# A state-space and expert kernel: the normalised input joins the shared experts' sum on TensorE instead of VectorE

**Profiler page.** How to read it: one execution, slowest core, us unless ns; L and a number is a source line. 1 busy time by engine, 2 the same in 40 slices (tenths; PEclk the granted TensorE clock), 3 DMA queues, 4 the chain that set the end, 5 groups by cost and what they waited for, 6 DMA issues and landing times.

```text
span 3316.9 us, 54521 instructions
## 1 busy us (share of the span) xinstructions
PE 2964.6 (89%) x18212; PEld 2157.9 (65%) x18212; DVE 3047.3 (92%) x3019; ACT 2740.4 (83%) x4827; POOL 2630.2 (79%) x1276
## 2 busy tenths in 40 slices
PE   7948899999999999999999999999999999989960
PEld 5636666676677667776777667776767667667640
DVE  5689999998999899999999899998999899879976
ACT  6868888888889888988888888988888888888851
POOL 1038878897889888988888788988889888878775
PEclk9979999999999999999999999999999999999985
DMA  6643322533354334433353334543353334434379
GB/s 248 249 160 122 95 83 93 174 100 106 118 168 129 107 107 148 150 112 111 118 173 117 96 121 132 160 129 106 120 164 112 109 111 151 147 120 135 99 258 355
DMA packets 188837, 465.46 MB, mean 140 GB/s; under 512 B 19757, under 2 KB 20269, under 8 KB 184339
## 3 DMA queue, kind: packets, MB, share of 16 engines
q1 hardware_dynamic: 177043, 424.29, 39.2%
q0 software_dynamic: 11520, 37.76, 3.4%
HBM read 383.32 MB, written 78.65 MB: 139 GB/s over the span
## 4 chain that ended last, share of the span: by engine, by line
PE 56%; DVE 16%; issue 10%; ACT 9%; DMA 4%; POOL 3%; SPq 1%; DVEq 0%; ACTq 0%; POOLq 0%
DVE h L1097 13%; PE hT L1320 13%; PE hT L1326 9%; PE FP L1275 7%; PE FP L1295 5%; PE hT L1342 5%; PE FP L1326 4%; ACT ch L860 4%; PE FP L1302 2%; PE FP L1289 2%; PE FP L1273 2%; POOL dbx L660 2%; PE hT L1203 2%; DVE yacc L1107 2%; PE FP L1284 2%
## 5 line engine op out<-in xcount | busy, mean ns | idle before, releaser
L660 POOL TENSOR_TENSOR dbx<-spl,bbc 128x1024 f32<-128x1024 f32 x1024 | 2400.8, 2363 | 488.1 <-DVE h L1097 401.9
L1097 DVE TENSOR_TENSOR_SCAN h<-dA,state,dbx 128x512 f32<-128x512 f32 x2048 | 2473.7, 1265 | 84.6 <-ACT dA L854 79.0
L854 ACT ACTIVATE dA<-sp,A 128x512 f32<-128x512 f32 x2048 | 1406.3, 688 | 222.7 <-DVE h L1097 217.2
L860 ACT ACTIVATE ch<-hT,cc 128x512 f32<-128x512 f32 x1536 | 1041.2, 678 | 155.6 <-PE hT L1320 69.2
L1320 PE MATMUL hT<-eye_sb,h 128*128 128x128 f32 x6144 | 941.0, 276 | 39.4 <-ACT ch L860 31.1
L1320 PEld LDWEIGHTS hT<-eye_sb,h 128*128 128x128 f32 x6144 | 727.2, 142 | 261.8 <-ACT ch L860 208.6
L1326 PEld LDWEIGHTS hT<-eye_sb,ch 128*128 128x128 f32 x4096 | 471.6, 142 | 363.8 <-ACT ch L860 187.0
L1326 PE MATMUL hT<-eye_sb,ch 128*128 128x128 f32 x4096 | 574.2, 278 | 97.0 <-ACT ch L860 96.2
L1107 DVE SCALAR_TENSOR_TENSOR yacc<-hT,cc,yacc 128x512 f32<-128x512 f32 x504 | 372.1, 738 | 59.1 <-PE hT L1320 57.7
L1342 PE MATMUL hT<-eye_sb,h 128*128 128x128 f32 x2048 | 348.2, 280 | 51.1 <-DVE h L1097 46.3
L1275 PE MATMUL FP<-wgu,xgT 128*128 128x512 f32 x640 | 319.7, 602 | 0.0
(11 more groups left out here) (207 smaller groups left out, 1979.9 us busy)
## 6 DMA issues: line engine op xcount, KB each, us to landing
bbc<-bt_scratch SPq DMA_DIRECT2D x512, 256.0 KB, 3.8
wgu<-in_ew SPq DMA_DIRECT2D x160, 512.0 KB, 3.8
wd<-in_ew SPq DMA_DIRECT2D x40, 512.0 KB, 4.0
xpw_sb<-in_ew SPq DMA_DIRECT2D x40, 512.0 KB, 3.8
y_scratch<-yo SPq DMA_DIRECT2D x80, 256.0 KB, 4.5
h<-in_x SPq DMA_DIRECT2D x8, 1024.0 KB, 8.5
spl<-u_scratch SPq DMA_DIRECT2D x32, 256.0 KB, 3.8
sp<-d_scratch SPq DMA_DIRECT2D x32, 256.0 KB, 3.6
```

What stands on the lines that cost most here:

```text
L660: pool.tensor_tensor(dbx[:, k % 2, at, :], spl[:, at, :], bbc[:, k, :].unsqueeze(1).to_broadcast([P, 2, T]), ALU.mult).then_inc(dbx_done, 1)
L854: act.activation(dA[g % 2][:], sp[:, g, :], ACT.Exp, scale=A[:, g, n % NS:n % NS + 1])\
L860: act.activation(ch[:, s - 1, :], hT[0 if s == 3 else s - 1][:], ACT.Copy, scale=cc[:, c * TS + s, q:q + 1]).then_inc(ch_done, 1)
L1097: dve.tensor_tensor_scan(h[:, n % 2, g, :], dA[g % 2][:], dbx[:, n % 2, g, :], state[:, g, begin:begin + 1], ALU.mult, ALU.add).then_inc(s ...
```

**Timings so far.**

- time, median of 3 runs: 3321.0 us (3319.9 to 3321.57)
- the profiled execution's own time: 3318.79 us
- its span in the trace: 3316.9 us
- TensorE (PE) busy: 2964.6 us, 89% of the span
- VectorE (DVE) busy: 3047.3 us, 92%
- ScalarE (ACT) busy: 2740.4 us, 83%
- GpSimd (POOL) busy: 2630.2 us, 79%
- mean granted TensorE clock: 0.964 of full speed
- chain that ended last, by engine: PE 56%, DVE 16%, issue 10%, ACT 9%, DMA 4%, POOL 3%

**Task.**

```python
xn = _layernorm(x)
s = _L0_attn_ref(xn, ...)      # h = dA * h + dt * b * xt, y = h @ c, for every token
g = _silu(_L0_ffn_ref(xn, ...))
x = x + s * g

def _L0_ffn_ref(x, ...):       # here x is xn
    routed = ...               # the top 2 of 16 experts for every token
    shared = jnp.sum(_experts_all(x, sg, sgb, sw1, sb1, sw2, sb2), axis=2)
    return x + shared + routed
```

**Modification.** TensorE adds `xn` itself: right after the bias matmul of each "sdown" turn, and in the same slot, four matmuls multiply the transposed input `x0T` (already on chip for the turns "gate" and "up") by the identity and accumulate into the bank. ScalarE copies the bank to `xn0`; VectorE's addition, the load of `xn` into `xn0` and its semaphore are gone.

```diff
-BY_DVE = ("up", "sdown", "list")
+BY_DVE = ("up", "list")
...
-            later = (q + 1, "xT"), (q + 2, "xn")
+            later = (q + 1, "xT"),
...
-            later = (2, "f"), (q + 1, "xT"), (9, "xn"), (self.end["s", TS - 1] // 3 + 2, "s")
+            later = (2, "f"), (q + 1, "xT"), (self.end["s", TS - 1] // 3 + 2, "s")
...
-                elif kind == "xn":
-                    if c:
-                        sp.wait_ge(f_out, c * 16)
-                    else:
-                        sp.wait_ge(bank_filled, ORD[c, ("list",)] + 1)
-                    sp.dma_start(xn0[:], xn_v[c]).then_inc(n_in, 16)
...
+                elif kind == "sdown":
+                    if at[0] == 0 and c:
+                        act.wait_ge(f_out, c * 16)
+                    act.activation(xn0[:, at[0], :], ffn[:], ACT.Copy).then_inc(bank_freed, 1)
...
-                else:
-                    s = at[0]
-                    if s == 0:
-                        dve.wait_ge(n_in, c * 16 + 16)
-                    dve.tensor_tensor(xn0[:, s, :], ffn[:], xn0[:, s, :], ALU.add).then_inc(bank_freed, 1)
...
-                        op = pe.matmul(ffn[:], WT[:, rows], eb2_sb[:], start=True, stop=False)
+                        pe.matmul(ffn[:], WT[:, rows], eb2_sb[:], start=True, stop=False)
+                        for g in range(G):
+                            op = pe.matmul(ffn[:, g * P:(g + 1) * P], x0T[:, g, rows], eye_sb[:], start=False, stop=False)
```

More of the change, by code:

```diff
@@ L383, in build @@
         u_in = [sem(f"u_in{i}") for i in range(G)]
-        n_in = sem("n_in")
         exp_done = sem("exp_done")
```

**Estimate beforehand.** TensorE was taken to carry the chain where the "sdown" turns run, with VectorE nearly full too. 28.5 - 2.7 + 3 = about 29 us, cut to 26 us for slack, gave 3347 us, between 3332 and 3358.

**Outcome.** The kernel now needs 1.0% more time.

| | before | after |
|---|---|---|
| time, median | 3321.28 us (3319.9 to 3322.1, 4 runs) | 3355.45 us (3350.81 to 3356.73, 4 runs) |
| ratio to before | | 1.0102, 95% interval 1.0089 to 1.0115 |
| span of the profiled execution | 3316.9 us | 3353.1 us |
| PE, DVE, ACT busy | 2964.6, 3047.3, 2740.4 us | 2993.9, 3032.8, 2755.2 us |

The change costs 34.2 us. TensorE is busy 29.3 us longer, VectorE 14.5 us less, ScalarE 14.8 us longer.

A forecast was written before the change was run, and what follows sets the result against it.

The forecast's parts named there:

- Matmuls at 0.89 us a turn: Main loop, 32 "sdown" turns: four added matmuls lengthen TensorE's chain by 0.89 us each turn, as the skip term, 28.5 us.
- Some of the sum is absorbed by the next slack: Main loop: the sum of about 29 us is partly absorbed by the next slack, so 26 us is forecast.
- VectorE's addition leaves the chain in 4 of 32 turns: "sdown" turns: removing VectorE's addition shortens the chain in only 4 turns, 4 x 0.67 = 2.7 us.
- The strongest case for the other side: Main loop: VectorE's scan backlog holds it, TensorE catches up; 22 us come off, about 3302 us; chance of faster 0.08.
- ScalarE's copies delay some scalings: ScalarE: 32 copies of about 0.60 us mostly fit, but some delay a `ch` scaling TensorE waits for; 3 us allowed.

**Why the prediction was nearly right, and where its sum was off.**

The forecast was 3347 us, 26 us slower, and 3332 to 3358 us; measured were 3355.45 us, 34.2 us slower. The 8 us between lie in the small terms: the matmuls came as priced, the rest of the change cost more than was allowed, and 3 us taken off for slack were not seen. The main cause is the one that it named: the four identity matmuls of each of the 32 "sdown" turns are TensorE time where TensorE carries the chain. With these matmuls alone added to the kernel before, VectorE's addition still in place, it took 3349.83 us, 28.8 us more, or 0.90 us a turn. With everything of the change but the matmuls, so that `xn` is missing from the sum, it took 3328.18 us, 7.1 us more than before.

**Matmuls at 0.89 us a turn, 28.5 us in all.** Right, 28.8 us measured. The price came from the row of another group of four such matmuls on the chain (0.89 us for eight records), not from busy time: the new group's busy time is 37.1 us, 8 us too much, and of the 1.09 us that the group takes on the chain 0.15 to 0.20 us had been paid before by the piece that came next. Between the first and the last turn of each chunk, where nothing else of the change showed, the trace has 0.89 us for each of 24 turns. With four transposes in place of the matmuls, half the records, the addition cost 0.40 us a turn, which confirms that the loss goes by TensorE's time. In the Trainium skill, "FP8 and Floating Point Precision", section "TensorE Precision Notes", a true FP32 product makes four passes through the array. By that, and with one column a cycle as an assumption, four passes of 128 columns at the 2.4 GHz level (the granted clock of the loop is 0.99) are an estimate of 0.21 us a matmul; the trace has 0.89 / 4 = 0.22 us and agrees in time, though it does not show the passes.

**Some of the sum is absorbed by the next slack, 29 us to 26 us.** Not seen: with the matmuls alone 28.8 us arrived where 28.5 were priced (24 to 36 us by the interval, which would leave room for 3 us). In that run VectorE did not catch up: its waits for ScalarE's exponentials and for TensorE's transposes rose from 79.0 to 88.6 us and from 57.7 to 71.9 us, 23.8 us together. That TensorE's later ends cause these waits is read from the trace and was not tested by itself.

**VectorE's addition leaves the chain in 4 of 32 turns, worth 2.7 us.** Not seen. The kernel without the matmuls, which has this relief in full, was 7.1 us slower and not faster; it has ScalarE's copies too, so the relief by itself was not measured. In that run VectorE's busy time fell by 16.4 us, and the same two waits rose by 23.5 us together, from 79.0 to 96.9 us and from 57.7 to 63.3 us: VectorE's time became idle time. The strongest case for the other side, 22 us back from VectorE and 3302 us, fell with it. The Trainium skill, "Perfetto Trace Analysis", section "Optimizing Scalar/DVE Operations", says that offloading work to ScalarE may make sense if VectorE is saturated. Here VectorE was 92% busy, and the runs show no gain from moving its addition to ScalarE: of the 32 additions only 4 were on the chain of waits in full, while the bias matmul of TensorE was in all 32 turns.

**ScalarE's copies delay some scalings, 3 us.** The delay that it named is there, and the allowance was too small. All that is not matmul was expected at 3 - 2.7 = 0.3 us and measured 7.1 us (3 to 10). In the trace of the kernel without the matmuls 6.4 us lie between a chunk's last "sdown" turn and the next chunk's first. There the copy stands ahead of the chunk's last scaling (`ch`) on ScalarE, waits 0.30 us for TensorE and delays it by 0.86 us, and the first exponentials of the next chunk too. With the copy placed behind that scaling the scaling came on time again, but what follows on ScalarE was still 0.47 us late, now by the copy itself. The kernel without matmuls then took 3324.45 us, 3.3 us more than before instead of 7.1, and the whole change 3353.33 us, 32.2 us more instead of 34.2; the intervals of both overlap those without the move. So the delay is shown and its share of the 7 us is open. With the copy on VectorE, where the addition had been, the change took 3349.3 us, no more than the matmuls alone (its interval of the ratio, 1.0068 to 1.0102, overlaps the change's, 1.0089 to 1.0115).

**What to carry to other kernels.**

Count on how many of its occurrences an operation lies on the chain of waits, and price it by the length that a like group has there; busy shares (here 94% and 95% for two engines) could not say which way this change would go. Where work leaves one nearly full engine for another, look at the receiver's order at the place of arrival: a copy that waits for its producer delays all that stands behind it on that engine. If TensorE must add a transposed tile, four transposes (`is_transpose=True`, one record each) ahead of an accumulating matmul cost 0.40 us here where four products with the identity cost 0.90 us.

**What the runs showed of the hardware that was not expected.**

The piece behind the 18-partition bias matmul is 0.15 to 0.20 us longer than its like elsewhere (1.06 us for two 512-column records against 0.86 us; 0.59 us for four transposes against 0.44 us), and this extra moves to whatever is put there. And the first `yacc` product, ahead of which no kernel of this study differs in its work, started at 224.6 to 228.0 us over the eight traces, a spread as large as some of the effects. The values fall into three groups: 224.6 to 224.7 us in three kernels, 226.4 us in three, and 227.9 and 228.0 us in the change and in its version with the later copy. So 3.3 us of what the change's trace lost may belong to the program as a whole and not to the added work; what makes it was not tried.
